# Router scores of two token tiles as two column groups of TensorE

### What does this kernel compute?

```python
x = x + attention(layernorm(x), ctx, ctx, mask, wq, bq, wk, bk, wv, bv, wo, bo)
h = layernorm(x).reshape(n, c)                  # n = 8192 tokens, c = 512
scores = (h @ Wg.T).T                           # the router: 8 experts x 8192 tokens
top_vals, token_idx = top_k(scores, n // 8)     # each expert takes its best 1024 tokens
token_w = softmax(top_vals)
xg = h[token_idx]
y = (silu(xg @ W1) * (xg @ W3)) @ W2 * token_w  # per expert
out = x + zeros(n, c).at[token_idx].add(y)
```

### What was edited?

The two token tiles get a column group of TensorE each: the weights of the router stand in columns 0 to 7 for the first tile and 32 to 39 for the second, and each matmul streams 128 tokens where one streamed 256. The scores of the second tile then come out 32 partitions further down, so VectorE copies each tile by itself into a buffer of its own partitions, and two DMAs store them. The semaphores that count these copies and stores count two for one.

```diff
-        rows3 = sb("rows3", [64 + E, QW], F32R)
-        mx_hi, mx_lo, rscore = rows3[0:HG, :], rows3[32:32 + HG, :], rows3[64:64 + E, :]
+        rows3 = sb("rows3", [96 + E, QW], F32R)
+        mx_hi, mx_lo = rows3[0:HG, :], rows3[32:32 + HG, :]
+        rscore = [rows3[64 + 32 * i:64 + 32 * i + E, 0:P] for i in range(2)]
...
             def store_router(b, t):
-                sp.wait_ge(rscore_done, RS * b + t + 1)
-                sp.dma_start(router_dram[bass.ds(b, 1), :, t * QW:(t + 1) * QW].rearrange("o e p -> e (o p)"), rscore.bitcast(F32)).then_inc(rscore_out, 16)
+                for i in range(2):
+                    sp.wait_ge(rscore_done, 2 * (RS * b + t) + i + 1)
+                    s = slice(t * QW + i * P, t * QW + (i + 1) * P)
+                    sp.dma_start(router_dram[bass.ds(b, 1), :, s].rearrange("o e p -> e (o p)"), rscore[i].bitcast(F32)).then_inc(rscore_out, 16)
...
                     for c in range(CT):
-                        last = nc.tensor.matmul(bank[0:E, 0:2 * P].rearrange("e (t p) -> e t p", t=2), wg[:, c, :],
-                                                ctx_f[:, :, c * P:(c + 1) * P], start=(c == 0), stop=(c == CT - 1))
+                        for i in range(2):
+                            last = nc.tensor.matmul(bank[32 * i:32 * i + E, 0:P], wg[:, c, :], ctx_f[:, i, c * P:(c + 1) * P],
+                                                    start=(c == 0), stop=(c == CT - 1), tile_position=(0, 32 * i))
...
                     if t > 0:
-                        dve.wait_ge(rscore_out, 16 * (RS * (b - 1) + t))
-                    nc.vector.tensor_copy(rscore.bitcast(F32), bank[0:E, 0:2 * P]).then_inc(rscore_done, 1)
+                        dve.wait_ge(rscore_out, 32 * (RS * (b - 1) + t))
+                    for i in range(2):
+                        nc.vector.tensor_copy(rscore[i].bitcast(F32), bank[32 * i:32 * i + E, 0:P]).then_inc(rscore_done, 1)
```

More of the change, by code:

```diff
@@ L230, in read_out @@
                 "rt": lambda: (xnT_done, KT * (b - 1) + t + 1),
-                "rs": lambda: (rscore_done, RS * (b - 1) + t + 1),
+                "rs": lambda: (rscore_done, 2 * (RS * (b - 1) + t + 1)),
                 "lt": lambda: (xT_lo_done, KT * (b + 1) + t + 1),
@@ L396, in body @@
                     if u == 7 and not first:
-                        sp.wait_ge(rscore_out, 16 * RS * b)
+                        sp.wait_ge(rscore_out, 32 * RS * b)
                         sp.sem_inc(rscore_seen, 1)
@@ L410, in _ @@
             sp.wait_ge(xn2_out, 16 * B)
-            sp.wait_ge(rscore_out, 16 * RS * B)
+            sp.wait_ge(rscore_out, 32 * RS * B)
         @block.tensor
```

### Where does the old version spend its time?

How to read it: one execution, slowest core, us unless ns; L and a number is a source line. 1 busy time by engine, 2 the same in 40 slices (tenths; PEclk the granted TensorE clock), 3 DMA queues, 4 the chain that set the end, 5 groups by cost and what they waited for, 6 DMA issues and landing times. The chain is left out here.

```text
span 3034.1 us, 46903 instructions
## 1 busy us (share of the span) xinstructions
PE 2838.9 (94%) x17729; PEld 2179.3 (72%) x17729; DVE 1801.2 (59%) x2786; ACT 1300.7 (43%) x2202; POOL 1517.7 (50%) x1004
## 2 busy tenths in 40 slices
PE   5999999999999999999999972699999999999998
PEld 3677777777777777777777741588888888788887
DVE  4776776777677677677677747635343443535331
ACT  2555655565555565556555531222222232222221
POOL 2787777787777778678778652111111111111111
PEclk9999999999999999999999985799999999999999
DMA  5455555546545555454554422123323231323321
GB/s 174 113 151 158 151 144 149 157 137 172 152 117 159 161 143 148 138 172 137 161 146 129 134 83 92 56 56 84 89 61 90 65 97 41 111 54 84 79 42 19
DMA packets 147303, 348.98 MB, mean 115 GB/s; under 512 B 16240, under 2 KB 17520, under 8 KB 140976
## 3 DMA queue, kind: packets, MB, share of 16 engines
q1 hardware_dynamic: 130736, 311.93, 35.2%
q0 software_dynamic: 14336, 33.56, 6.2%
q10 hardware_dynamic: 2048, 1.05, 0.1%
HBM read 227.33 MB, written 117.70 MB: 114 GB/s over the span
## 5 line engine op out<-in xcount | busy, mean ns | idle before, releaser
L659 ACT ACTIVATE probs<-ps_exp 128x512 f32<-128x512 f32 x1024 | 611.2, 599 | 473.9 <-PE ps_exp L490 458.8
L843 DVE TENSOR_REDUCE mx<-ps_max 128x1 f32<-128x512 f32 x1024 | 671.3, 685 | 184.2 <-PE ps_max L480 179.3
L990 POOL TENSOR_TENSOR psumk<-psumk,probs 128x1024 f32<-128x1024 f32 x256 | 612.4, 2392 | 27.9 <-ACT probs L659 1.8
L1688 POOL DMA_INDIRECT out<-y,idx_out x64 | 102.8, 1606 | 920.7 <-DVE y L1584 672.4
L990 POOL TENSOR_TENSOR psumk<-probs 128x1024 f32<-128x1024 f32 x128 | 304.3, 2377 | 368.0 <-PE ps_av L518 341.6
L490 PEld LDWEIGHTS ps_exp<-qs,ks 100*128 100x128 f32 x2048 | 368.6, 191 | 156.2 <-DMA qs<-rows 52.8
L490 PE MATMUL ps_exp<-qs,ks 100*128 100x256 f32 x2048 | 436.4, 296 | 34.5 <-DMA qs<-rows 32.4
L480 PE MATMUL ps_max<-ks,qs 98*128 98x512 f32 x1024 | 401.6, 413 | 15.2 <-DVE mx L843 11.2
L1442 PE MATMUL ps_h<-exT_hi,ew_hi 128*128 128x512 f32 x1024 | 401.9, 392 | 1.5 <-DVE exT_lo L1560 1.5
L1442 PE MATMUL ps_h<-exT_lo,ew_hi 128*128 128x512 f32 x1024 | 399.4, 390 | 0.0
L1442 PE MATMUL ps_h<-exT_hi,ew_lo 128*128 128x512 f32 x1024 | 399.0, 390 | 0.0
(11 more groups left out here) (206 smaller groups left out, 4947.7 us busy)
## 6 DMA issues: line engine op xcount, KB each, us to landing
qs<-q_parts SPq DMA_DIRECT2D x192, 256.0 KB, 4.5
ks<-k_parts SPq DMA_DIRECT2D x192, 256.0 KB, 6.6
w_stage<-in_weights SPq DMA_DIRECT2D x48, 1024.0 KB, 5.0
tok<-in_x SPq DMA_DIRECT2D x32, 1024.0 KB, 7.1
k_parts<-k_st SPq DMA_DIRECT2D x64, 512.0 KB, 2.9
q_parts<-q_st SPq DMA_DIRECT2D x64, 512.0 KB, 6.3
ctx_f<-in_ctx SPq DMA_DIRECT2D x64, 256.0 KB, 7.7
out<-tok SPq DMA_DIRECT2D x64, 256.0 KB, 4.1
```

What stands on the lines that cost most here:

```text
L659: nc.scalar.activation(probs[:, kt, h, :], ps_exp[:, h, :], ACT.Exp, scale=SCALE).then_inc(exp_done, 1)
L843: nc.vector.tensor_reduce(out=mx[:, qt, pair:pair + 1], in_=ps_max[:, qt, :], axis=AX_X, op=ALU.max).then_inc(max_done, 1)
L990: nc.gpsimd.tensor_tensor(out=psumk[:, :, :], in0=probs[:, 0] if step == 0 else psumk[:, :, :], in1=probs[:, step + 1], op=ALU.add).then_i ...
L1688: pool.indirect_dma_start(out=out, out_offset=bass.IndirectOffsetOnAxis(ap=idx_out[:, i:i + 1], axis=0), in_=y[:, i % HTT, :], in_offset=N ...
```

### How long did it take before?

| | before |
|---|---|
| time, median of 3 runs | 3033.56 us (3032.57 to 3034.28) |
| the profiled execution | 3036.09 us, span 3034.1 us |
| TensorE busy | 2838.9 us, 94% of the span |
| VectorE, ScalarE, GpSimd busy | 59%, 43%, 50% |
| granted TensorE clock, mean | 0.971 of full speed |

### What happened to the run time?

The kernel now needs 1.0% less time.

| | before | after |
|---|---|---|
| time, median | 3033.07 us (3030.49 to 3034.28, 4 runs) | 3002.59 us (2997.17 to 3004.47, 4 runs) |
| ratio, 95% interval | | 0.9898 (0.9881 to 0.9915) |
| the profiled execution | 3036.09 us, span 3034.1 us | 2997.17 us, span 2995.2 us |

The kernel is 30.5 us faster, about 1.0%. The profiled executions are 38.9 us apart, more than the medians; the reason for the rest comes further down.

A forecast was written before the change was run, and what follows sets the result against it. TensorE was taken to set the attention stage's time. Saving 0.6 us in each of 32 router jobs gives 19 us; less some 3 us of waits, the forecast was 3017 us, range 3007 to 3031 us.

The forecast's parts named there:

- What bounds the kernel: Attention stage: TensorE sets the time, busy 1365.42 of 1400 us, so work taken from its queue comes off the end.
- The time of a job after the change: Router job on TensorE: sixteen instructions in two column groups take 1.2 us instead of 1.82, saving 0.6 us.
- Waits that take back some of it: Some 3 us of the saving goes to waits for VectorE's two small copies and for the stacked queries.
- The two jobs at the end: Last two router jobs: they save about as much as the two additional stores cost.
- The slow case: Router job: sixteen weight loads of 90 ns do not hide; a job takes 3.2 us, kernel ends near 3078 us.

### Why was the prediction wrong in size?

The prediction was 3017 us (3007 to 3031), a gain of 16 us; measured were 3002.59 us for 3033.07, a gain of 30.5. The measured time lies 4.4 us below the range. The direction and the mechanism were right, three terms of the sum were not: the time of a job after the change, above all, and two smaller ones. A job here is the router's scores of 256 tokens, on TensorE.

The cause of the gain: the router's matmuls of two token tiles stream through two column groups of TensorE at the same time, so that a job holds TensorE for 0.98 us in place of 1.82. In the attention stage that time comes off the end: each of the 30 jobs within the batches shortens the stretch of TensorE's work that it stands in by 0.87 us, 26.1 us together, and the two behind the last batch save 2.5 us, 28.6 us in all. With both tiles in one column group, and the same sixteen matmuls, two copies and two stores as in the change, the kernel took 3030.63 us, where the kernel before took 3030.81 beside it. The Trainium skill, "TensorE: Matmul & The Clock Gate", section "The mechanism", says that matmuls at different tile positions overlap and start some 4 ns apart; the trace agrees that they overlap, with 7 ns between the starts of a pair.

**What bounds the kernel: right.** The prediction held that TensorE sets the time of the attention stage, since it is busy for 1365.42 of 1400 us there. With half of the router's product left out of the kernel before, TensorE's time for a job fell to 0.96 us, and the kernel took 3000.56 us, the same as with the change.

**The time of a job after the change: mis-sized.** The prediction took 1.2 us a job, from the products of probabilities with the values, where four groups share TensorE: 218.07 us of busy time over 3296 instructions, 66 ns each, and so 0.05 us of each round of four not hidden, which it then added to rounds of two. Busy time was the wrong measure. By the records the last matmul of a block ends after the next block has begun, so that the busy time of each holds the overlap. In the profile before (TensorE's timeline: start us, us, instruction):

```profile
804.50 0.64 PE L510 MATMUL ps_av<-probs,v 128*32 128x256 f32 x8
804.95 0.61 PE L518 MATMUL ps_av<-psumk,ones 128*32 128x256 f32 x8
805.38 1.48 PE L510 MATMUL ps_av<-probs,v 128*32 128x256 f32 x24
806.79 0.66 PE L461 MATMUL ps_job<-ident,tok 128*128 128x128 f32 x4
```

The eight at 804.50 us are busy for 0.64 us, 80 ns each, but the next block begins 0.45 us after them, 56 ns each. The 24 are busy for 1.48 us and take 1.41 from start to start, 59 ns each; sixteen at that rate take 0.94 us, close to the 0.98 measured. In the records of the change the rounds of two are 109 to 113 ns apart, which leaves nothing of the 0.05 us on top of the 0.11 that the prediction assumed for the matmul itself. This term makes 30 x (0.87 - 0.6) = 8.1 us of the miss.

**Waits that take back some of it: wrong.** The prediction deducted 3 us, without a working, for VectorE's second copy and for stacked queries that arrive just in time. A batch has eight units, and the transposes of the maxima, one in each, part TensorE's work into eight stretches; six hold no router job, and the median of none of these grew by over 0.06 us. The two copies cost nothing that shows: with two copies and stores alone in the kernel before, the time was 3031.81 us for 3030.81, a ratio of 0.9999 (0.9989 to 1.0009). Of new waits for stacked operands the profile after has two between 240 and 1680 us, both for the keys, 0.8 us together.

**The two jobs at the end: wrong.** The prediction's text had their saving paid back by the two additional stores, though its sum counted them among the 32 jobs at 0.6 us each. The two stores in place of one cost 0.11 us there: from the start of the last copy to the load of the scores are 2.23 us before (1825.70 to 1827.93) and 2.34 after (1785.75 to 1788.09). The first of the two jobs runs at the lower clock level, 1.2 GHz (granted clock 0.50), after TensorE has waited, and went from 3.57 to 1.88 us; the two save 2.5 us, where the sum had 1.2. This is 1.3 us of the miss.

**The slow case: refuted.** The prediction priced sixteen weight loads of 90 ns that do not hide at 3.2 us a job. They hide: a job of the change takes 0.98 us, and even with all sixteen in one column group, where no other group's matmul could cover them, it takes 1.84 us.

The prediction's sum was 32 x 0.6 - 3 = 16.2 us. With the three terms put right it is 16.2 + 8.1 + 3 + 1.3 = 28.6 us, what the trace gives. The medians are 30.5 us apart against the first runs of the kernel before and 28.2 against the 19 later ones, so what is left lies within the spread of the runs.

The profiles themselves are 38.9 us apart. Some 8 us of that lie in the second units of the batches: the profile before has four stretches at half the clock there, each behind a wait of 1.5 to 1.7 us for a DMA, and the profile after none. Their number differs between executions: two variants that ran as long as the kernel before showed one and two of them. Whether the change makes them rarer as well, one profile of each kernel cannot show.

### What carries over to other kernels?

A product with few output rows uses few of TensorE's columns (8 here); two such products in two column groups, with their matmuls taking turns, took 0.98 us where matmuls over both tiles at once took 1.82. Take turns in the program's order: with one product's eight matmuls behind the other's the job took 1.41 us. Read what a group of matmuls costs from the start of its first to the start of the next instruction, not from its busy time, which also holds what overlaps the next block: eight matmuls of the product with the values showed 0.64 us busy and took 0.45.

### What did the runs show that was not expected?

- TensorE starts matmuls of another column group ahead of earlier ones in the program: with the second tile's eight matmuls behind the first tile's, the second tile's first one started 5 ns after the first tile's fifth, and four of the eight rounds ran side by side.
- Weight loads of 90 ns hide behind matmuls of the same column group that come every 109 ns: sixteen of each took 1.84 us.
- All eight stretches at half the granted clock that the six profiles show between 240 and 1680 us stand behind a wait of TensorE of 1.5 to 1.8 us for the rows of the maxima, and the intervals with one are 1.7 to 2.1 us longer than their median; one wait of 1.76 us, in the kernel with half the router's width, was not followed by one. Up to four of them in an execution can make a part of the spread of about 10 us between runs of one kernel; that they do was not traced run by run.
